# A decoder of two layers: five scan states of sixteen driven by GpSimd, centring moved to GpSimd, another order at the end

**Profile.** How to read it: one execution, slowest core, us unless ns; L and a number is a source line. 1 busy time by engine, 2 the same in 40 slices (tenths; PEclk the granted TensorE clock), 3 DMA queues, 4 the chain that set the end, 5 groups by cost and what they waited for, 6 DMA issues and landing times.

```text
span 1753.4 us, 20989 instructions
## 1 busy us (share of the span) xinstructions
PE 1416.1 (81%) x8424; PEld 673.2 (38%) x8456; DVE 930.0 (53%) x1462; ACT 774.7 (44%) x1305; POOL 445.4 (25%) x238
## 2 busy tenths in 40 slices
PE   3789878788799887798898887797798776786696
PEld 1234434234244443233344443243244342233574
DVE  4953434966843444956843346956723555943111
ACT  5544334644544435645444435545434335513122
POOL 0720000641800010723700011814500010810242
PEclk8999899999999899999999999999998899997798
DMA  9100000000000000000000000000002000000202
GB/s 266 39 0 0 1 1 1 1 4 4 3 0 1 1 9 5 0 4 7 1 0 1 2 13 0 1 5 1 0 1 97 1 13 1 0 1 2 79 26 87
DMA packets 23906, 29.86 MB, mean 17 GB/s; under 512 B 1926, under 2 KB 20877, under 8 KB 23072
## 3 DMA queue, kind: packets, MB, share of 16 engines
q1 hardware_dynamic: 21216, 20.16, 4.3%
q0 software_dynamic: 2592, 8.35, 1.3%
HBM read 18.54 MB, written 10.56 MB: 17 GB/s over the span
## 4 chain that ended last, share of the span: by engine, by line
PE 56%; DVE 20%; POOL 9%; ACT 8%; issue 5%; DMA 1%; another core or an unknown queue 0%; POOLq 0%; DVEq 0%; SPq 0%
POOL arena L391 7%; PE ps L614 6%; PE ps L597 6%; PE ps L705 6%; DVE arena L1378 6%; PE ps L500 5%; PE ps L728 4%; PE ps L683 4%; PE ps L709 3%; DVE mx L1494 3%; PE ps L887 2%; PE ps L898 2%; ACT arena L1159 2%; POOL lent L379 1%; DVE ps L1373 1%
## 5 line engine op out<-in xcount | busy, mean ns | idle before, releaser
L500 PE MATMUL ps<-arena,pw 128*128 128x512 f32 x512 | 249.0, 611 | 11.8 <-POOL arena L391 11.8
L1378 DVE TENSOR_TENSOR_SCAN arena<-dA,ps 128x1024 f32<-128x1024 f32 x96 | 219.5, 2287 | 3.9 <-POOL arena L391 0.7
L1159 ACT ACTIVATE arena<-ps 128x512 f32<-128x512 f32 (+1 forms) x256 | 136.5, 593 | 141.2 <-PE ps L709 71.5
L365 POOL DMA_INDIRECT slots<-lent,place x32 | 31.6, 986 | 587.9 <-DVE place L1482 579.3
L1494 DVE TENSOR_REDUCE mx<-ps 128x16 f32<-128x2048 f32 (+1 forms) x64 | 119.1, 1865 | 112.9 <-PE ps L683 112.7
L391 POOL TENSOR_TENSOR arena<-arena,sq 128x1024 f32<-128x1024 f32 x64 | 150.6, 2353 | 61.0 <-PE ps L500 38.0
L391 POOL TENSOR_TENSOR arena<-arena,rs 128x1024 f32<-128x1024 f32 x64 | 150.5, 2352 | 14.9 <-DVE arena L1378 14.9
L705 PE MATMUL ps<-shared 32*128 32x512 f32 (+1 forms) x512 | 132.9, 677 | 11.5 <-ACT top_rows L1143 8.2
L500 PEld LDWEIGHTS ps<-arena,pw 128*128 128x128 f32 x512 | 95.5, 193 | 116.1 <-issue 75.8
L1117 ACT ACTIVATE arena<-ps 128x512 f32<-128x512 f32 x128 | 76.3, 597 | 137.6 <-PE ps L614 137.5
L614 PE MATMUL ps<-even_result,moe_in 128*128 128x512 f32 x256 | 134.4, 610 | 0.0
(11 more groups left out here) (380 smaller groups left out, 2261.7 us busy)
## 6 DMA issues: line engine op xcount, KB each, us to landing
slots<-blank SPq DMA_DIRECT2D x1, 2600.0 KB, 34.4
pw<-params SPq DMA_DIRECT2D x1, 2169.0 KB, 12.9
choices<-blank SPq DMA_DIRECT2D x1, 2048.0 KB, 39.2
moe_in<-w_in POOLq DMA_DIRECT2D x1, 2048.0 KB, 16.5
moe_out<-w_out POOLq DMA_DIRECT2D x1, 2048.0 KB, 21.5
moe_in<-w_in SPq DMA_DIRECT2D x1, 2048.0 KB, 7.2
moe_out<-w_out SPq DMA_DIRECT2D x1, 2048.0 KB, 11.7
shared<-choices SPq DMA_DIRECT2D x8, 256.0 KB, 5.2
```

Of the source, the lines that this page charges most:

```text
L500: mm = pe.matmul(ps[:, 4 + h, :], ident, seed[:, h, :] if n < 0 else hc[:, n % 2, h, :], start=(n < 0), stop=(n == NS - 1))
L1159: act.activation(pt[0:keys, u, :], ps[0:keys, 4 + k % 3, :], ACT.Exp, scale=scale).then_inc(S("exp"), 1)
L1378: dve.tensor_tensor_scan(hs[:, n % 2, :, :].rearrange("p h t -> p (h t)"), decays.rearrange("p h t -> p (h t)"), drive.rearrange("p h t -> ...
```

**Old kernel.**

| what | value |
| --- | --- |
| median of 3 runs | 1756.37 us (1753.9 to 1758.76) |
| the profiled execution, its own time | 1755.18 us |
| its span in the trace | 1753.4 us |
| busy: TensorE, VectorE, ScalarE, GpSimd | 1416.1, 930.0, 774.7, 445.4 us |
| chain that ended last, by engine | TensorE 56%, VectorE 20%, GpSimd 9%, ScalarE 8% |
| last scan stage, first product of VectorE to last product of GpSimd | 1488.9 to 1545.1 us |
| four states of it, scan to scan (1505.95 to 1519.53) | 13.6 us |
| granted TensorE clock, 1600 to 1633 us (norm, routing, load of the rows) | 0.50 |
| granted TensorE clock, 1633 to 1722 us (the experts) | 0.95 |
| 16 up matmuls of the first expert, of the third | 7.52, 4.57 us |
| first transposes of the results to last scaling | 1732.3 to 1750.8 us |

**Task.**

```
for each layer-normed block, x = layernorm(x + block(x)):
  Mamba  : h_n[t] = exp(delta[t] a_n) h_n[t-1] + (delta[t] u[t]) B_n[t]     n = 0..15, 256 channels
           y[t]   = sum_n h_n[t] C_n[t] + D u[t];  out = (y * silu(z)) @ W_out
           (in the first layer followed by a dense mixture of 8 experts)
  attention with a context of 77 tokens; attention with gated heads (layer 0)
last block: top 2 of 8 experts for each token, capacity 640 for each expert:
  rank  = running count of the tokens of an expert; kept if rank < 640
  y_e   = gelu(x_e @ c_fc[e]) @ c_proj[e];   out[token] = sum_k weight_k * y_k
  x     = layernorm(x + out)        # no scale or shift
```

**Modification.** Five states of sixteen (1, 4, 7, 10, 13) are driven by GpSimd, which has a third buffer for its products, the tile `cv` of the convolution. The centring of `moe_out` goes to GpSimd, as sums by halves, ahead of the scatter in the last group. The ranking is cut in two, `label` and `rank`. At the end TensorE gets filler matmuls (`stay_awake`), the transposes of the next expert but one come ahead of `down`, each `down` chunk has its own bank and is weighted and sent by itself, and the mean of the last norms follows the next group's transposes.

```diff
-        hc = part(2048, 2048).rearrange("p (s h t) -> p s h t", s=2, h=HALF)
+        hc = [part(a, 1024).rearrange("p (h t) -> p h t", h=HALF) for a in (2048, 3072)] + [cv]
-        POOL_STATES = (1, 5, 9, 13)
+        POOL_STATES = (1, 4, 7, 10, 13)
...
+        NEXT, LAST_ROW = (C_BANK[ROWS.index(("c", NS - 2 + i)) % 2] for i in range(2))
...
+            def centre_out():
+                pool.wait_ge(S("moe_in1"), 32)
+                for e in range(EXPERTS):
+                    w = moe_out[:, e, :, :]
+                    pool.tensor_tensor(means[:, :, 0:64], w[:, :, 0:64], w[:, :, 64:128], ALU.add).then_inc(S("halved"), 1)
+                    n = 64
+                    while n > 1:
+                        n //= 2
+                        pool.wait_ge(S("halved"), e * 8 + 7 - n.bit_length())
+                        ins = pool.tensor_tensor(means[:, :, 0:n], means[:, :, 0:n], means[:, :, n:2 * n], ALU.add)
+                        ins.then_inc(S("halved"), 1)
+                    pool.wait_ge(S("halved"), e * 8 + 7)
+                    pool.tensor_scalar(means[:, :, 0:1], means[:, :, 0:1], -1.0 / D, None, ALU.mult).then_inc(S("halved"), 1)
+                    pool.wait_ge(S("halved"), e * 8 + 8)
+                    pool.tensor_tensor(w, w, means[:, :, 0:1].broadcast_to([128, SLICES, D]),
+                                       ALU.add).then_inc(S("out_centred"), 1)
+                    pool.wait_ge(S("out_centred"), e + 1)
...
+                    if l and g + 1 == GROUPS:
+                        centre_out()
                     if l and g:
                         scatter(g - 1)
...
-                        if n >= 2:
-                            pool.wait_ge(S("summed"), turn * (NS + 1) + n)
-                        pool.tensor_tensor(hc[:, n % 2, :, :], hs[:, n % 2, :, :],
+                        if n >= 3:
+                            pool.wait_ge(S("summed"), turn * (NS + 1) + n - 1)
+                        pool.tensor_tensor(hc[n % 3], hs[:, n % 2, :, :],
...
+            stay_awake(4, 4)
             pe.wait_ge(S("res6"), GROUPS)
...
+            stay_awake(4, 2)
             pe.wait_ge(S("squared"), LAST + 1)
...
+            stay_awake(4, 6)
             turn_rows(GROUPS - 1)
+            stay_awake(4, 8)
             count(GROUPS - 1)
+            stay_awake(4, 64)
...
             def down(e):
                 pe.wait_ge(S("gelu"), UPS + (e + 1) * SLICES)
-                if e:
-                    pe.wait_ge(S("weighted"), GROUPS * EXPERTS + 2 * e)
                 for c in range(CHUNKS):
+                    n = e * CHUNKS + c
+                    if n >= 2:
+                        pe.wait_ge(S("weighted"), GROUPS * EXPERTS + n - 1)
                     for f in range(SLICES):
-                        mm = pe.matmul(ps[:, 6 + c // 3, c % 3 * D:(c % 3 + 1) * D],
-                                       hidden[e % 2][f][:, c * L:(c + 1) * L], moe_out[:, e, f, :],
+                        mm = pe.matmul(ps[:, 6 + n % 2, 0:D], hidden[e % 2][f][:, c * L:(c + 1) * L], moe_out[:, e, f, :],
                                        start=(f == 0), stop=(f == SLICES - 1))
-                    if c == 2 or c == CHUNKS - 1:
-                        mm.then_inc(S("down"), 1)
+                    mm.then_inc(S("down"), 1)
...
             up(0)
+            turn_places(1)
             for e in range(EXPERTS):
                 if e + 1 < EXPERTS:
-                    turn_places(e + 1)
                     up(e + 1)
+                if e + 2 < EXPERTS:
+                    turn_places(e + 2)
                 down(e)
...
+            stay_awake(4, 24)
+            for g in range(GROUPS + 1):
+                if g < GROUPS:
                     # wait for the rows of group g, transpose and add them (as before)
+                if g:
+                    pe.wait_ge(S("squared"), norms_before(7, g - 1) + 1)
...
+                    pe.matmul(ps[:, 3 + g, :], W("mean"), sq_of[(g - 1) % 2][:, :], start=True, stop=True).then_inc(S("var"), 1)
...
-                    if g + 1 == GROUPS and j:
-                        dve.wait_ge(S("moe_in1"), 32)
-                        for e in ((), (0, 1, 2), (3, 4, 5), (6, 7))[j]:
-                            centre_out(e)
...
             choose(GROUPS - 1, routes)
+            label(GROUPS - 1, routes)
             count(GROUPS - 1)
             rank(GROUPS - 1, routes)
...
+            enter(0)
+            enter(1)
+            for e in range(EXPERTS):
+                if e + 2 < EXPERTS:
+                    enter(e + 2)
+                for k in range(CHUNKS):
+                    dve.wait_ge(S("down"), UPS + e * CHUNKS + k + 1)
+                    dve.tensor_scalar(ye[e][:, k, :], ps[:, 6 + (e * CHUNKS + k) % 2, 0:D],
+                                      xs[:, e, k, D + 1:D + 2], None, ALU.mult).then_inc(S("weighted"), 1)
```

More of the change, by code:

```diff
@@ L146, in decoder_kernel @@
         b_sb = lent[:, HALF * TOK:]
+        means = lent[:, 2 * SEQ * ROW:2 * SEQ * ROW + 256].rearrange("p (f n) -> p f n", f=SLICES)
         rows = lent[:, 0:2 * SEQ * ROW].rearrange("p (k t r) -> p k t r", k=2, t=SEQ)
@@ L208, in decoder_kernel @@
         apart = sb("apart", [128, 6, SEQ])
+        numbers = sb("numbers", [128, 2, SEQ])
         goal = sb("goal", [128, EXPERTS, CAPACITY // 128], U32)
@@ L267, in decoder_kernel @@
         DRIVE, C_BANK = (0, 2), (6, 7)
-        OUT_BANK = (6, 0)
         TOP_BANK = (7, 0, 0, 0)
-        POOL_STATES = (1, 5, 9, 13)
+        POOL_STATES = (1, 4, 7, 10, 13)
         OWN_STATES = [n for n in range(NS) if n not in POOL_STATES]
@@ L279, in decoder_kernel @@
                 ROWS.append(("b", _n + 2))
+        NEXT, LAST_ROW = (C_BANK[ROWS.index(("c", NS - 2 + i)) % 2] for i in range(2))
+        OUT_BANK = (NEXT, 0)
         def copied_before(r):
@@ L288, in decoder_kernel @@
         ORDER = (6, 1, 2, 3, 4, 5)
-        CENTRE, MEAN = [0] * 6 + [1], [1] * 6 + [7]
+        CENTRE, MEAN = [0] * 6 + [1], [1] * 6 + [LAST_ROW]
         LAST = 6 * GROUPS
@@ L399, in _ @@
                 for c in range(CHUNKS):
-                    pool.wait_ge(S("weighted"), GROUPS * EXPERTS + e * 2 + (1 if c < 3 else 2))
+                    pool.wait_ge(S("weighted"), GROUPS * EXPERTS + e * CHUNKS + c + 1)
                     pool.indirect_dma_start(choices, bass.IndirectOffsetOnAxis(ap=goal[:, e, c:c + 1], axis=0),
@@ L453, in ahead_rank @@
             def ahead_rank():
-                ahead_dbl(6, 0, RANK)
+                ahead_dbl(NEXT, 0, RANK)
             def ahead_bc():
-                ahead_dbl(7, RANK, 2 * NS)
+                ahead_dbl(LAST_ROW, RANK, 2 * NS)
             def ahead_dt(n):
@@ L499, in add_up @@
                     for h in range(HALF):
-                        mm = pe.matmul(ps[:, 4 + h, :], ident, seed[:, h, :] if n < 0 else hc[:, n % 2, h, :],
+                        mm = pe.matmul(ps[:, 4 + h, :], ident, seed[:, h, :] if n < 0 else hc[n % 3][:, h, :],
                                        start=(n < 0), stop=(n == NS - 1))
@@ L893, in down @@
                 pe.wait_ge(S("gelu"), UPS + (e + 1) * SLICES)
-                if e:
-                    pe.wait_ge(S("weighted"), GROUPS * EXPERTS + 2 * e)
                 for c in range(CHUNKS):
+                    n = e * CHUNKS + c
+                    if n >= 2:
+                        pe.wait_ge(S("weighted"), GROUPS * EXPERTS + n - 1)
                     for f in range(SLICES):
-                        mm = pe.matmul(ps[:, 6 + c // 3, c % 3 * D:(c % 3 + 1) * D],
-                                       hidden[e % 2][f][:, c * L:(c + 1) * L], moe_out[:, e, f, :],
+                        mm = pe.matmul(ps[:, 6 + n % 2, 0:D], hidden[e % 2][f][:, c * L:(c + 1) * L], moe_out[:, e, f, :],
                                        start=(f == 0), stop=(f == SLICES - 1))
-                    if c == 2 or c == CHUNKS - 1:
-                        mm.then_inc(S("down"), 1)
+                    mm.then_inc(S("down"), 1)
             pe.wait_ge(S("moe_in1"), 32)
-            pe.wait_ge(S("weights_centred"), 2 + EXPERTS)
+            pe.wait_ge(S("out_centred"), EXPERTS)
             turn_places(0)
             up(0)
+            turn_places(1)
             for e in range(EXPERTS):
                 if e + 1 < EXPERTS:
-                    turn_places(e + 1)
                     up(e + 1)
+                if e + 2 < EXPERTS:
+                    turn_places(e + 2)
                 down(e)
@@ L919, in _ @@
                 pe.matmul(ps[:, g, :], W("center"), x5[:, (g + 1) * TOK:(g + 2) * TOK], start=True, stop=False)
[L920 to L930, removed]
+            stay_awake(4, 24)
+            for g in range(GROUPS + 1):
+                if g < GROUPS:
+                    pe.wait_ge(S(f"landed{g}"), 48)
+                    for t in range(SEQ):
+                        for k in range(2):
+                            mm = pe.matmul(ps[:, g, t * L:(t + 1) * L], both[g][:, k, t, :], ident, start=False,
```

(59 more changed lines are left out.)

**Forecast.** The bound differs by place: VectorE and GpSimd waiting on each other in scan stages, centring on VectorE, and the end. Gains of 19, 14 and 15 us sum to 48, with 3 kept back: 1711 us, range 1699 to 1727 us.

**After the run.** New time over old: 0.9735, so faster.

The changed kernel took 1708.7 us (median of four runs, 1707.7 to 1712.9) against 1755.7 us before: a ratio of 0.9735, 95% interval 0.9713 to 0.9757, or 47 us less. The prediction was 1711 us, 1699 to 1727 us.

The account below looks back on a forecast made before the run.

Parts of the forecast that it names:

- reserve of 3: Scan stages: 3 us of the forecast gain kept back, since both engines are full there and any late row shows.
- the scan stages: Eight stages: 1.2 us of work and 1.2 us of waits less, 2.4 us a stage, 19 us in all.
- the experts: Expert loop: the 0.89 us copy between transposes and matmuls goes, seven times, transposes stay on TensorE: 4 us.
- the writes and the ranking: End: one row write less after the last matmul, and shorter ranking: 3 us together.
- the centring: Last group's first attention: weight centring leaves VectorE, and GpSimd's adds, perhaps 30 us, fit before the next scan stage: 14 us.
- the last norms: End: overlapped, so three waits for a square and a 1.13 us mean matmul become shorter: 3 us.
- the norm ahead of the routing: End: about 2 us gained there, named together with the fillers that should keep the clock high.
- figures by threes: Scan stages: three states take VectorE 9.3 us and GpSimd 9.4 us, both nearly full; before, four states took 13.6 us.
- the way to the slow side: Late hand-overs cost 4 us a stage, GpSimd's adds take back 14, fillers delay experts 8: about 1780 us; slower: 0.02.
- the first matmuls: Expert loop: the first 16 run at the low clock (7.52 us against 4.57); fillers should keep it high: 3 us.

**Why the prediction was right.**

The kernel became 47 us faster, because three things were shortened that lay on the chain. Half of it came in the eight scan stages, 23.6 of the 47.5 us between the two traces, by a fifth state of sixteen driven by GpSimd together with a third buffer for its products (the median rose by 17.4 us when both were undone). 11.9 us came in the attention where the centring of the last weights had stood on VectorE between the heads (18 us when it alone was put back, 16.5 of the 23.4 us of the traced execution in that attention). 14.3 us came at the end, whose loops (6.7 us) and fillers (3.2 us) were undone one at a time. The four medians add up to 45 of the 47 us, but not each by its own work: the traced executions with the centring, the loops or the fillers undone also differ by 7, 4.5 and -2 us from the changed kernel's in parts that are the same code.

The forecast was 1711 us, 48 us less before a reserve of 3. That the sum came so near is in part luck, as its terms missed both ways. In the traces the scan stages gave 4.6 us more than forecast, the experts 1.3 and the writes and the ranking together 0.9 more, the centring 2.1 and the last norms 2.9 less, the norm ahead of the routing the 2 us of the forecast, and all else took 2.3 us more, for which no term stood.

**Scan stages: the forecast was 2.4 us a stage, 19 us, half from a VectorE product less and half from fewer waits.** Direction and mechanism were right, the size by stage was too small and the size in the total too large. The eight stages fell from 432.7 to 409.1 us, 2.9 a stage. (The forecast's own figures by threes, 9.4 us for three states against 13.6 for four before, come to 4.3 us a stage; the 2.4 us did not follow from them.) The product less gives 0.8 us a stage instead of 1.2: with four states and three buffers the stages took 415.6 us. The rest, 2.1 us a stage, is the third buffer: GpSimd had stood 38.0 us in all for TensorE's sums and stands 0.4 us now. But undoing both cost only 17.4 us, although the stages grew by 23.7: the three attentions "r" between scan stages ran 5.2 us longer in the changed kernel than with both undone, two of them at a granted clock of 0.94 instead of 0.97.

**The two parts of the scan change were forecast as a plain sum, and they are not.** Five states with two buffers took 1739.1 us, 13.0 us more than four with two (1726.1). The fifth drive brings GpSimd to 21 x 2.35 = 49.4 us of work in a stage of 51.1 us; with nothing to spare, every wait for TensorE lengthens the stage, and it grew to 55.3 us. The prediction named this as the way to the slow side ("every late hand-over stalls the scan", 4 us a stage). That is 4.2 us a stage when the buffer is missing, and does not occur when it is there.

**Centring: the forecast was 14 us.** In the two traces the attention fell from 77.0 to 65.1 us, 11.9. With the centring put back alone it took 81.6 us, 16.5 more, in the slowest of four executions, and the median rose by 18 us, which holds slower parts elsewhere too. The 14 us was the difference of two attentions of before and held TensorE's waits and the low clock behind them, so it was right in kind. Two things moved it. TensorE waited 4.84 us twice behind the centring, and the clock behind that varies: granted 0.77 over the attention of 81.6 us and 0.85 over that of 77.0, with the same two waits. And the GpSimd version, 29.2 us of work where 30 had been put, is not free: the attention is still 2.1 us longer than that of the group before (65.1 against 63.0 us). Some of this is the clock again (0.90 against 0.92): in three other kernels with the centring on GpSimd the clock was 0.92 in both attentions, and the last one was 0.5 to 1.0 us longer.

**Experts and fillers: the forecast was 4 us for the copy between transposes and matmuls and 3 us for the first matmuls, 7 us together.** The loop fell by 8.3 us. Taking out the copy was worth more than the 4 us: the gap also held the hand-overs and the three transposes that the first copy waits for, 1.03 us for each of seven experts after the transposes are paid, 7.2 us. The first 16 matmuls still took 6.21 us, not 4.57: TensorE idled 5 us between the last filler and the arrival of the rows, and the clock was low again. The forecast of fillers that "keep it high" failed at this place: the matmuls took 1.3 us less than before instead of 3, and even that is not shown to be the fillers' (6.94 us in the kernel without them, 6.2 to 7.6 us in the six with them). Ahead of it the fillers did what was expected: without them the norm ahead of the routing was 3.2 us longer (53.6 against 50.4 us), and from there to the places it was 1.4 us longer (10.0 against 8.6).

**Last norms: the forecast was 3 us from overlapping; it was 0.1, and this is the step that failed.** From the first transposes to the end of the last scaling it took 18.4 us, 18.5 before. ScalarE does square, logarithm and exponential group by group, so only 0.55 us a group could be hidden, three times, and the first mean gave 1.3 us of that back, standing behind the second group's transposes. With the fillers kept and the old order it took 16.8 us, as the first transposes ran at the high clock (2.05 us instead of 3.78). The new order took 16.5 us in the one kernel where all of it ran at the high clock (five states and two buffers, the same code here): it hides 0.3 us in all. In the changed kernel this was lost again to the clock, 0.9 us at its first transposes (3.0 us to the first square) and 0.8 us at the last mean (1.9 us instead of 1.1). TensorE stands 1.9 us ahead of that mean in both kernels, so this wait alone doesn't settle the clock.

**One row write less behind the last matmul, and shorter ranking: the forecast was 3 us together; it was 3.9, in part by the fillers.** GpSimd sends a chunk each 1.28 us and TensorE makes one each 0.89 us, so GpSimd is behind at the end: it had five writes left at the last scaling before and has four now. From that scaling to the landing of the first results it took 10.8 us instead of 11.7, 1.0 us less. From the last norm of the input to the places it took 8.6 us instead of 11.5, 2.9 less, of which 1.4 go with the fillers and 1.5 are left for the ranking.

**The reserve of 3 us for the scan stages was needed elsewhere.** Attention "r" of the first two groups took 59.6 and 59.9 us from the last scan to the next stage, where it had taken 57.3 and 57.6. The granted clock over each was 0.94 instead of 0.97. TensorE's timeline in the second, in the changed kernel:

```profile
791.38 1.84 PE L734 MATMUL ps<-shared 32*77 32x512 f32 x6
793.15 1.50 PE L738 MATMUL ps<-top_rows,minus 128*77 128x512 bf16 x3
```

The same matmuls take 1.09 and 0.84 us in the cycles before and after, and the granted clock of that stretch is below full, 0.66, with TensorE busy for 4.63 of the 5 us:

```profile
790.00:795.00 5.00, 4.63 (x43) 1.94 (x44) 0.96 (x2) 0.92 (x2) 0.00 (x0) 0.66 0.02 3
```

Within that attention the order of the work is the same as before. Why the clock falls there was not settled, but it is not tied to the code: the kernel without the fillers at the end is the same up to there, and its three attentions "r" took 58.2 to 58.4 us at a granted clock of 0.97. Against the 57.3 to 57.6 us of before, 0.6 to 1.1 us remain at that clock, without a cause found. In all, 2.3, 2.3 and 0.5 us in three attentions "r" and 1.7 us in the preparation of the last stage gave back about 7 us; the stretch between the first two scan stages gained 3.5 us by the opposite luck, at a granted clock of 0.99 instead of 0.96.

**What to carry to other kernels.**

Where two engines hand work to each other and a third one frees their buffers, move work onto a nearly full engine together with a buffer that takes up the third one's waits, not alone (here +13 us alone, -17 us together). Before a loop is reordered to overlap, follow one group through the program of every engine; an engine that does its steps group by group keeps the old pace. What sits between two steps of TensorE can cost twice, its own length and a low clock behind it (here 8.4 us of waits in an attention that was 18.6 us longer). And where a median moves by 3 to 7 us, compare the stretches that were not changed before the whole is put down to the part that was.

**What the runs showed of the hardware.**

A short VectorE cast waited for the end of a GpSimd add that had started just ahead of it. In the attention that GpSimd's centring overlaps, VectorE's timeline, and GpSimd's at the same time:

```profile
1357.10 1.08 DVE L1549 CAST tops<-mx 128x16 bf16<-128x16 f32 x1
1358.21 0.23 DVE L1550 TENSOR_TENSOR tops<-mx,tops 128x16 bf16<-128x16 f32 x1
```

```profile
1357.07 1.05 POOL L381 TENSOR_TENSOR moe_out<-moe_out,lent 128x512 f32<-128x512 f32 x1
```

The same cast takes 0.20 us in the group before; here it ended at 1358.18, just behind GpSimd's 1358.12. Three more casts of that attention that began within a GpSimd add took 0.23 to 0.29 us instead of 0.18 to 0.20, and ended 0.03 to 0.06 us behind that add. Where the cast began first it lost nothing: in the kernel with four states and three buffers it began at 1362.28 us and the same add of GpSimd at 1362.30, and the cast took 0.20 us; with the old loops at the end it was the same 0.02 us and 0.20 us. The slow cast is not what makes that attention 2.1 us longer than the one before: it took 65.1 us with it, and 65.0 and 64.9 us in the two kernels without it, at the same granted clock of 0.90. At a clock of 0.92 the attention with GpSimd's adds was 0.5 to 1.0 us longer, so of the 2.1 us some 1.1 to 1.6 go with the clock (an estimate from these times). The page "SBUF — State Buffer" of the Trainium skill says in its section "Who interferes with whom" that casts can take the port pair that VectorE shares with GpSimd, and that whichever starts first holds it for its whole instruction; the traces agree, with GpSimd starting 0.03 us earlier in the slow case and 0.02 us later in the others.

The long operations of the scan stages did not disturb each other, though both engines were nearly full: scans took 2.28 to 2.29 us and GpSimd's products 2.35 us on average before and after. The scan at 325.16 us of the kernel before, during which GpSimd worked for only a fifth of the time, took 2.29 us too. The same section says that a VectorE instruction with at most one input in SBUF, outside such modes, does not contend with GpSimd; these scans have one input in PSUM each, and the trace agrees.
